# Two layer norms applied on ScalarE, and a plain row maximum as the normaliser of h

**Profiler page.** How to read it: one execution, slowest core, us unless ns; L and a number is a source line. 1 busy time by engine, 2 the same in 40 slices (tenths; PEclk the granted TensorE clock), 3 DMA queues, 4 the chain that set the end, 5 groups by cost and what they waited for, 6 DMA issues and landing times.

```text
span 4327.2 us, 99674 instructions
## 1 busy us (share of the span) xinstructions
PE 3723.6 (86%) x30756; PEld 2360.9 (55%) x30756; DVE 3614.5 (84%) x10322; ACT 2843.9 (66%) x4652; POOL 1930.9 (45%) x2326
## 2 busy tenths in 40 slices
PE   1688988989889898888999898898989989889886
PEld 0345555555555555555555555555555555555553
DVE  6668888888888888888888888888888888888875
ACT  2356666766667666666767676676666777676663
POOL 2324444444444444444444444444444444444423
PEclk9789999999999999999999999999999999999997
DMA  1111111111111111111111111111111111111110
GB/s 35 30 31 32 31 33 40 39 39 25 40 24 39 40 39 32 31 31 34 39 39 39 26 39 24 40 39 39 26 37 25 39 39 40 33 32 34 24 37 9
DMA packets 140813, 145.43 MB, mean 34 GB/s; under 512 B 22880, under 2 KB 123616, under 8 KB 140256
## 3 DMA queue, kind: packets, MB, share of 16 engines
q1 hardware_dynamic: 140256, 138.55, 14.5%
HBM read 87.10 MB, written 50.33 MB: 32 GB/s over the span
## 4 chain that ended last, share of the span: by engine, by line
PE 62%; DVE 12%; issue 11%; ACT 9%; POOL 4%; DMA 1%; DVEq 1%; ACTq 0%; SPq 0%; POOLq 0%
PE mix L675 12%; PE pv_bank L658 7%; PE mix L539 7%; PE g_bank L539 5%; PE s_bank L539 4%; PE s_bank L559 4%; PE s_bank L577 4%; PE trb L594 3%; PE tra L594 2%; PE g_bank L577 2%; PE u_bank L559 2%; PE u_bank L539 2%; ACT hT L789 2%; DVE s_max L997 2%; PE s_bank L578 1%
## 5 line engine op out<-in xcount | busy, mean ns | idle before, releaser
L997 DVE TENSOR_REDUCE s_max<-s_bank 128x1 f32<-128x256 f32 (+3 forms) x1280 | 559.2, 470 | 103.8 <-PE s_bank L560 98.6
L675 PE MATMUL mix<-wd_p,hT 128*128 128x256 f16 (+1 forms) x4608 | 633.3, 279 | 6.4 <-ACT hT L789 3.4
L483 POOL TENSOR_TENSOR rstd<-mean_var,cst 128x1 f32<-128x1 f32 x384 | 146.7, 382 | 1033.6 <-DVE mean_var L1099 887.6
L784 ACT ACTIVATE probs<-s_bank,cst 128x512 f32<-128x512 f32 x768 | 533.4, 695 | 102.3 <-PE s_bank L578 99.7
L675 PEld LDWEIGHTS mix<-wd_p,hT 128*128 128x128 f16 (+1 forms) x4608 | 415.3, 99 | 146.4 <-issue 60.4
L997 DVE TENSOR_REDUCE s_max<-u_bank 128x1 f32<-128x128 f32 (+2 forms) x768 | 368.6, 508 | 147.1 <-PE u_bank L560 146.6
L502 POOL TENSOR_TENSOR h_scaled<-h,h_rec 128x704 f32<-128x704 f32 x256 | 354.7, 1386 | 272.5 <-DVE h_rec L1062 271.8
L559 PE MATMUL s_bank<-k_rows,q_rows 66*128 66x256 f16 (+3 forms) x1280 | 349.2, 314 | 127.7 <-DVE h L1011 69.6
L490 POOL TENSOR_TENSOR h_parts<-h_q,h_mul_hi 128x704 f16<-128x704 f16 x256 | 364.1, 1422 | 203.6 <-DVE h_mul_lo L1130 203.6
L490 POOL TENSOR_TENSOR z_parts<-z_q,z_mul_hi 128x256 f16<-128x256 f16 x256 | 157.5, 615 | 576.1 <-DVE z_mul_lo L1047 576.1
L658 PE MATMUL pv_bank<-probs,v_aug 128*32 128x512 f32 (+3 forms) x4096 | 386.1, 449 | 32.2 <-issue 32.2
(11 more groups left out here) (199 smaller groups left out, 9995.6 us busy)
## 6 DMA issues: line engine op xcount, KB each, us to landing
q_rows<-bounce SPq DMA_DIRECT2D x256, 128.0 KB, 3.7
k_rows<-bounce SPq DMA_DIRECT2D x256, 128.0 KB, 3.7
x_in<-in_L_attn_x_dram SPq DMA_DIRECT2D x128, 128.0 KB, 2.0
bounce<-q_parts SPq DMA_DIRECT2D x64, 256.0 KB, 2.1
bounce<-k_parts SPq DMA_DIRECT2D x64, 256.0 KB, 2.1
out_dram<-y_out SPq DMA_DIRECT2D x128, 128.0 KB, 2.3
q_rows<-m_hi SPq DMA_DIRECT2D x256, 2.0 KB
q_rows<-m_lo SPq DMA_DIRECT2D x256, 2.0 KB
```

Source lines behind the costliest of these rows:

```text
L675: last = pe.matmul(mix[:, 0:D], hT[0:f_rows[c], n % 2, c, a, :], wd_p[0:f_rows[c], c, b, :], start=(c == 0 and p == 0), stop=(c == KF - 1 ...
L784: act.activation(probs[:, q % 4, u, :], (s2_bank, g_bank)[u % 2][:, :], ACT.Exp, scale=score_mul).then_inc(exp_done, 1)
L997: last = dve.tensor_reduce(s_max[:, n % 2, TILES * a + i:TILES * a + i + 1], (s1_bank, u_bank)[u % 2][:, at:at + (i + 1) * P], X_AXIS, ALU ...
```

**Old kernel.**

| | before |
|---|---|
| time, median of 3 runs | 4326.84 us (4325.94 to 4328.22) |
| span of the profiled execution | 4327.2 us |
| TensorE matmul (PE) | 3723.6 us busy, 86% |
| VectorE (DVE) | 3614.5 us, 84% |
| ScalarE (ACT) | 2843.9 us, 66% |
| GpSimd (POOL) | 1930.9 us, 45% |
| chain that ended last | PE 62%, DVE 12%, issue 11%, ACT 9%, POOL 4% |
| mean granted TensorE clock | 0.940 |

**Computes.**

```python
def _layernorm(x, axis=-1, eps=1e-05):
    m = jnp.mean(x, axis=axis, keepdims=True)
    v = jnp.var(x, axis=axis, keepdims=True)
    return (x - m) / jnp.sqrt(v + eps)

def fp4_quant_dequant(x):      # blocks of 16 along the last dim
    ...
    scale = jnp.max(jnp.abs(xb), axis=-1, keepdims=True) / 6.0
    scale = jnp.maximum(scale, jnp.float32(1e-12))
    xn = xb / scale
    idx = jnp.searchsorted(_MID, jnp.abs(xn))
    q = _GRID[idx] * jnp.sign(xn) * scale
    ...

def _L0_ffn_ref(x, w_gate, w_up, w_down):
    gate = fp4_linear(x, w_gate)          # 256 -> 704
    y = fp4_linear(x, w_up)
    h = jax.nn.silu(gate) * y
    return fp4_linear(h, w_down)          # 704 -> 256
...
x = x + 0.5 * _L0_ffn_ref(_layernorm(x), ...)
x = x + _L0_attn_ref(_layernorm(x), ...)
x = x + 0.5 * _L0_ffn_ref(_layernorm(x), ...)
```

**Change tried.** The mean subtraction and scaling of both norms move from VectorE (one tensor_scalar each) to ScalarE (one Identity activation each, with scale = rstd and bias = -mean * rstd). GpSimd computes the bias, with two more small instructions for each norm. VectorE waits for the finished z instead of the root, and no longer waits for the root of za.

In stage D the power of two that normalised the block scales of h is replaced by the largest scale of the row. The factors of two products (NUDGE on both reciprocals, 2^12 and the weights' undo factors) go into constants, and UP's undo factor is applied when h is formed. The instructions that took the exponent bits, multiplied by NUDGE (twice), built y_mul and cast h_mul are gone; h_mul_hi and h_mul_lo are computed from the scales directly. Allocations of the setup are cut from the diff.

```diff
@@ -45,6 +45,9 @@
 NUDGE = 1.0 - 2.0**-22
+SIXTH_UP = float(np.float32(SIXTH * (1.0 + 2.0**-22)))
+DOWN = SIXTH / SIXTH_UP
+H_LIFT = 2.0**12
 LIFT = 2.0**22
 LEAST = (1.0 + 2.0**-20) * LIFT
@@ -477,12 +483,15 @@
             pool.wait_ge(w_top, 1)
             pool.partition_all_reduce(wtop[:, :], wmax[:, 24:32], P, bass.bass_isa.ReduceOp.max).then_inc(w_topped, 1)
-            def root(slot, stats, added, rooted, n):
+            def root(slot, stats, added, rooted, shift, n):
                 pool.wait_ge(stats, (n + 1).value)
                 pool.tensor_tensor(rstd[:, slot, 0:1], mean_var[:, slot, 1:2], eps, ALU.add).then_inc(added, 1)
-                pool.wait_ge(added, (n + 1).value)
+                pool.tensor_scalar(rstd[:, slot, 3:4], mean_var[:, slot, 0:1], -1.0, 1.0, ALU.mult, ALU.mult).then_inc(added, 1)
+                pool.wait_ge(added, ((n + 1) * 2).value)
                 pool.tensor_tensor(rstd[:, slot, 1:2], rstd[:, slot, 0:1], neg_half, ALU.pow).then_inc(rooted, 1)
+                pool.wait_ge(rooted, (n + 1).value)
+                pool.tensor_tensor(rstd[:, slot, 2:3], rstd[:, slot, 3:4], rstd[:, slot, 1:2], ALU.mult).then_inc(shift, 1)
             def rescale(parts, q, muls, blocks, ready):
@@ -502,9 +511,9 @@
                     pool.tensor_tensor(by_block(h_scaled[:, :]), by_block(h[:, n % 2, :]), over_blocks(h_rec[:, 0:NBLK], NBLK),
                                        ALU.mult).then_inc(h_lifted, 1)
                 if st.has("A"):
-                    root(0, z_stats, z_eps, z_rstd, st.n("A"))
+                    root(0, z_stats, z_eps, z_rstd, z_shift, st.n("A"))
                 if st.has("N"):
-                    root(1, a_stats, a_eps, a_rstd, st.n("N"))
+                    root(1, a_stats, a_eps, a_rstd, a_shift, st.n("N"))
                 if st.has("D"):
                     pool.wait_ge(h_rounded, (st.n("D") + 1).value)
@@ -870,6 +879,10 @@
                     act.wait_ge(m_rows, (st.n("M") * 32).value)
                     act.wait_ge(trb_full, (st.n("trb", "M") + 1).value)
                     act.activation(m_hi[:, :], trb[0:2 * TILES, 0:P], ACT.Copy, scale=-1.0 / 256).then_inc(trb_hi, 1)
+                if st.has("A"):
+
+                    act.wait_ge(z_shift, (st.n("A") + 1).value)
+                    act.activation(z[:, :], source(st, st.s), ACT.Identity, bias=rstd[:, 0, 2:3], scale=rstd[:, 0, 1:2]).then_inc(z_done, 1)
                 silu_unit(st, 0)
                 if st.has("G"):
                     t = j - 4
@@ -882,6 +895,11 @@
                     act.wait_ge(pv_full, (st.n("PV") + 1).value)
                     act.activation(oT_un[:, :], pv_bank[:, :], ACT.Copy).then_inc(pv_taken, 1)
                 silu_unit(st, 1)
+                if st.has("N"):
+
+                    act.wait_ge(a_shift, (st.n("N") + 1).value)
+                    act.activation(za[:, st.number("N") % 2, :], x_mid[:, j - 3, :], ACT.Identity,
+                                   bias=rstd[:, 1, 2:3], scale=rstd[:, 1, 1:2]).then_inc(a_ready, 1)
                 qk_high(st, 0, 0)
                 qk_high(st, 1, 1)
                 vee(st, 1)
@@ -955,11 +973,11 @@
                 dve.tensor_scalar(w_scale[m], wrec[:, m:m + 1], up, None, ALU.mult)
                 last = dve.tensor_scalar(w_undo[m], wpow[:, m:m + 1], 1.0 / up, None, ALU.mult)
             setup.link(last)
-            dve.tensor_scalar(gate_undo, w_undo[4], 1.0, None, ALU.mult)
-            dve.tensor_scalar(h_floor, w_scale[5], 1e-12, None, ALU.mult)
+            dve.tensor_scalar(gate_undo, w_undo[4], DOWN, None, ALU.mult)
+            dve.tensor_scalar(h_floor, w_undo[6], 0.5 * 1e-12 / H_LIFT, None, ALU.mult)
             dve.tensor_scalar(score_mul, w_undo[0], w_undo[1], DH**-0.5, ALU.mult, ALU.mult)
             dve.tensor_scalar(o_undo, w_undo[2], w_undo[3], None, ALU.mult)
-            setup.link(dve.tensor_scalar(y_undo, w_undo[5], w_undo[6], 0.5 * 2.0**-12, ALU.mult, ALU.mult))
+            setup.link(dve.tensor_scalar(up_mul, w_undo[5], w_undo[6], 0.5 * DOWN * DOWN, ALU.mult, ALU.mult))
             dve.tensor_scalar(spare, w_undo[0], 1.0, None, ALU.mult).then_inc(w_all, 1)
             for u, (n, m, rows, cols, c, dst) in enumerate(w_turns):
                 dve.wait_ge(w_hi, u + 1)
@@ -1008,7 +1022,8 @@
                     g = st.n("C") * NCH + (u + 1)
                     dve.wait_ge(silu_done, g.value)
                     dve.wait_ge(up_full, g.value)
-                    dve.tensor_tensor(h[:, n % 2, u * CH:(u + 1) * CH], silu[:, u, :], (u_bank, s1_bank)[u][:, 0:CH], ALU.mult).then_inc(h_done, 1)
+                    dve.scalar_tensor_tensor(out=h[:, n % 2, u * CH:(u + 1) * CH], in0=(u_bank, s1_bank)[u][:, 0:CH], scalar=up_mul,
+                                             in1=silu[:, u, :], op0=ALU.mult, op1=ALU.mult).then_inc(h_done, 1)
             def qk_low(st, half, a):
                 name = "QK"[a] + str(half)
@@ -1026,10 +1041,11 @@
                     chain_of_b = Chain(chain_a, st.n("B") * A_LINKS, A_LINKS - 1)
                 if of_d:
                     nd = st.number("D")
+                    scales, peak = h_scale[:, nd % 2, 0:NBLK], h_scale[:, nd % 2, NBLK:NBLK + 1]
                     chain_of_d = Chain(chain_d, st.n("D") * D_LINKS)
                     dve.wait_ge(h_done, (st.n("D") * NCH + NCH).value)
-                    chain_of_d.add(dve.tensor_reduce(h_scale[:, 0:NBLK], by_block(h[:, nd % 2, :]), X_AXIS, ALU.max, apply_absolute_value=True))
+                    chain_of_d.add(dve.tensor_reduce(scales, by_block(h[:, nd % 2, :]), X_AXIS, ALU.max, apply_absolute_value=True))
                 maxima(st, 0)
                 if of_b:
@@ -1037,7 +1053,7 @@
                     chain_of_b.add(dve.scalar_tensor_tensor(out=z_lift[:, :], in0=z_abs[:, :], scalar=LEAST, in1=z_scaled[:, :], op0=ALU.max, op1=ALU.add))
                 if of_d:
                     chain_of_d.settle()
-                    chain_of_d.add(dve.tensor_scalar(h_scale[:, 0:NBLK], h_scale[:, 0:NBLK], SIXTH, h_floor, ALU.mult, ALU.max))
+                    chain_of_d.add(dve.tensor_scalar(scales, scales, SIXTH_UP / H_LIFT, h_floor, ALU.mult, ALU.max))
                 if of_b:
                     chain_of_b.settle()
@@ -1047,7 +1063,7 @@
                     dve.tensor_tensor(z_mul_lo[:, :], z_scale[:, :], z_mul_hi[:, :], ALU.subtract).then_inc(z_rounded, 1)
                 if of_d:
                     chain_of_d.settle()
-                    chain_of_d.add(dve.tensor_reduce(h_amax[:, :], h_scale[:, 0:NBLK], X_AXIS, ALU.max))
+                    chain_of_d.add(dve.tensor_reduce(peak, scales, X_AXIS, ALU.max))
                 maxima(st, 1)
                 if st.has("OP"):
                     t, par = j - 4, (i - 1) % 2
@@ -1057,13 +1073,11 @@
                                              op0=ALU.mult, op1=ALU.add).then_inc(mix_free, 1)
                 if of_d:
                     chain_of_d.settle()
-                    chain_of_d.link(dve.tensor_scalar(h_scale[:, NBLK:NBLK + 1].bitcast(U32), h_amax[:, :].bitcast(U32), EXPONENT, None, ALU.bitwise_and))
-                    chain_of_d.link(dve.reciprocal(h_rec[:, :], h_scale[:, :]))
-                    dve.tensor_scalar(h_rec[:, 0:NBLK], h_rec[:, 0:NBLK], NUDGE, None, ALU.mult).then_inc(h_recs, 1)
+                    dve.reciprocal(h_rec[:, :], h_scale[:, nd % 2, :]).then_inc(h_recs, 1)
                     dve.wait_ge(h_ready, (st.n("D") * 2).value)
-                    chain_of_d.add(dve.tensor_scalar(h_mul[:, :], h_scale[:, 0:NBLK], h_rec[:, NBLK:NBLK + 1], 2.0**12, ALU.mult, ALU.mult))
-                    dve.tensor_scalar(y_mul[:, nd % 2:nd % 2 + 1], h_scale[:, NBLK:NBLK + 1], y_undo, None, ALU.mult)
+                    dve.wait_ge(h_recs, (st.n("D") + 1).value)
+                    chain_of_d.add(dve.tensor_scalar(h_mul_hi[:, :], scales, h_rec[:, NBLK:NBLK + 1], None, ALU.mult))
                 qk_low(st, 0, 1)
                 qk_low(st, 1, 0)
                 maxima(st, 2)
@@ -1084,9 +1098,6 @@
                                       grid[:, :, :, 0:DH],
                                       o_rec[:, :, :].rearrange("p t (c o) -> p t c o", o=1).broadcast_to((P, TILES, 4, DH)),
                                       ALU.mult).then_inc(trb_free, 1)
-                if of_d:
-                    chain_of_d.settle()
-                    dve.tensor_scalar(h_mul_hi[:, :], h_mul[:, :], 1.0, None, ALU.mult)
                 if of_a:
                     chain_of_a.settle()
                 maxima(st, 4)
@@ -1094,7 +1105,7 @@
                     dve.wait_ge(h_lifted, (st.n("D") + 1).value)
                     dve.wait_ge(h_mag, (st.n("D") + 1).value)
-                    chain_of_d.add(dve.scalar_tensor_tensor(out=h_lift[:, :], in0=h_abs[:, :], scalar=LEAST, in1=h_scaled[:, :], op0=ALU.max, op1=ALU.add))
```

(47 more changed lines are left out.)

**Predicted.** The prediction took TensorE to bound 62% of the chain, with gains only in the tail from gate product to next exponential; about 0.2 us a step over 256 steps, about 50 us, gave 4280 us, range 4195 to 4365 us.

**Effect.** The kernel now needs 3.2% more time.

| | before | after |
|---|---|---|
| time, median | 4327.12 us (4325.94 to 4328.22, 4 runs) | 4463.81 us (4457.81 to 4470.24, 4 runs) |
| ratio to before | | 1.0319, 95% interval 1.0304 to 1.0334 |
| span of the profiled execution | 4327.2 us | 4466.3 us |
| mean granted TensorE clock | 0.940 | 0.939 |

The account below looks back on a forecast made before the run.

Parts of the forecast that it names:

- VectorE loses about 2.0 us of work a step: VectorE, every step: the change was to take away about 2.0 us of its work.
- Most of it lies where TensorE sets the pace: Most of VectorE's 2.0 us lies where TensorE bounds the step (62% of the chain), so only the tail counts.
- the late SiLU: ScalarE: z's Identity ahead of the 1.28 us SiLU table load moves both SiLUs back by 0.4 to 0.6 us.
- The gain of about 50 us: Whole kernel: 0.2 us saved a step over 256 steps, about 50 us.
- 1.9 us freed in an N step: N step's tail: VectorE's 0.45 us wait for the root and 1.46 us for za go; 0 to 0.3 us kept.
- two more GpSimd operations for each of two norms: GpSimd, ahead of h_parts: two more small operations for each norm, up to 0.75 us each, as a delay.
- The z Identity on ScalarE, 0.4 to 0.6 us: ScalarE, ahead of SiLU's table load: delay of 0.4 to 0.6 us, estimated from VectorE's 0.40 us for z.
- The other side, at 4400 us: GpSimd's four root operations at 0.75 us make 128 steps 0.7 us later: about 4400 us; slower by over 0.2%: 0.25.

**Why the prediction was wrong.**

**The outcome and its cause.** The forecast was 4280 us (4195 to 4365), 66% for faster; the kernel took 4463.8 us. The loss has one cause with two halves, the holding of one VectorE instruction and a ring of waits in which that time is paid for. The small multiplication h_mul_hi starts together with GpSimd's h_scaled and is held until that ends: 1388 ns against 240 ns before, 294 us over 256 steps. And the new place of the norm, on ScalarE ahead of SiLU's table load, closes a ring from step to step: h_scaled, VectorE's queue to bn_aggr, four GpSimd operations, z, table load, SiLU, the product h, the scales and parts of z, and h_scaled again. h_scaled stands on the chain that ended last in about 180 of 256 steps, and in one before. By an estimate, the 1.15 us that h_mul_hi is held, in 180 steps, come to 207 us. Releasing GpSimd only after h_mul_hi, with all else of the change kept, gave 4264.8 us, 199 us less. Moving z behind SiLU, with h_mul_hi still held 1383 ns, gave 4277.4 us, 186 us less. Either edit makes the change a gain over before, of 1.5% and 1.3%. The second edit keeps all GpSimd operations and ScalarE's load, which rules these out as the cause. The holding is not harmless without the ring, though: with the norms back on VectorE and h_mul_hi still held the kernel took 4389.1 us, and 4318.9 us with h_mul_hi moved, so it cost 70 us there. How it costs time in that kernel stays open.

**"VectorE loses about 2.0 us of work a step."** This is the step that failed first: the holding of h_mul_hi was put at nothing. The forecast counted the instructions that go and took the one that stays at its old duration. The trace after shows 0.59 us less a step, not 2.0; the held instruction accounts for 1.15 us of the 1.4 us that are missing. The 2.0 us was high even without it: with GpSimd released after h_mul_hi it was 1.45 us less, and the product h, now with a third operand, took 0.14 us a step more. The diff puts VectorE behind the very semaphore that releases GpSimd, where the old h_mul had slipped in 0.16 us ahead of h_scaled. A like sign stood in the profile before: za took 1439 ns at the mean (413 ns at the least) for work like z's 412 ns, and in the step read for the forecast it started 0.06 us behind GpSimd's h_parts. The forecast read that row as a cost that would go, and did not ask which other instruction would come to stand beside a GpSimd operation.

**"Most of it lies where TensorE sets the pace."** True before (TensorE 62% of the chain), not after (19%). This is the second step that failed. The forecast priced the late SiLU as a delay of 0.4 to 0.6 us inside one step, the duration of z alone. It did not see that the root, for which VectorE had waited 7.9 us in all ahead of z, would now hold up SiLU on ScalarE, so that VectorE's queue from h_scaled to bn_aggr came onto the path. ScalarE waited 191.0 us for the root, in 157 steps; with h_mul_hi moved back it was 99.0 us. VectorE's wait for SiLU went from 30.6 us to 322.1 us in all. That wait is a mark of the ring, not a cost by itself: with h_mul_hi moved back it was still 281.4 us in a kernel of 4282.9 us.

**The gain of about 50 us.** With the holding gone, the change gives 4264.8 or 4282.9 us, against 4329.8 and 4325.4 us of before beside them: 65 and 42 us. The size fits the kernel without that one fault, but that is in part luck: TensorE has 29% and 24% of the chain in those two kernels, not the 62% that the forecast built on, and its own terms do not add up to it. It set 1.9 us freed in an N step (a step in which za is computed too) against a SiLU later by 0.4 to 0.6 us and two more GpSimd operations for each of two norms at up to 0.75 us, and kept 0 to 0.3 us; at those prices the sum would be negative. What makes the gain up was not taken apart; the plain maximum and the constants alone give 0.2% (4318.9 us), the norms alone lose 0.6% (4347.8 us), and together they gain 1.1 to 1.5%. The granted clock was 0.964 and 0.952 in those two profiles against 0.940 before, but it was also 0.953 with the norms back on VectorE and h_mul_hi held, which took 4389.1 us; how much of the gain the clock accounts for stays open.

**The z Identity on ScalarE, 0.4 to 0.6 us.** It was estimated from VectorE's 0.40 us and measured 599 ns, the upper end. The Trainium skill, in "ScalarE: Activation LUTs", section "What ACT_TABLE_LOAD costs", gives 280 ns plus 0.833 ns an element with a bias by pointer and about 93 ns for a further pointer, which comes to an estimate of 586 ns for 256 elements; the trace agrees within 13 ns.

**The other side, at 4400 us.** That way had GpSimd's root operations at 0.75 us each making h_parts and the next step late. The root did come onto the path, but by holding up SiLU. GpSimd's two new operations took 192 and 386 ns at the mean, and the two old ones 312 and 551 ns. The price was too low because the held instruction was not in it.

**What to carry to other kernels.**

When VectorE and GpSimd are released by one event, look at what each does next: a short VectorE instruction can be held for the whole of a long GpSimd one, and issuing it just ahead of the release cost a quarter of a microsecond here instead. Before moving a step to a less busy engine, follow what that engine does behind it: an in-order queue hands the wait on, and a result that was hardly waited for (here the root, 7.9 us in all before and 191.0 us after) can come to hold up all that stands behind it. A chain in which the same pieces return once a step is a ring. Here a shorter piece in it (199 us) and a cut through it (186 us) helped about equally.

**What the runs showed of the hardware that was not expected.**

An identical instruction, 44 elements in one tensor_scalar from SBUF to SBUF, took 248 to 254 ns or 1383 to 1388 ns, by whether GpSimd's tensor_tensor was running when it began; in the step read that one had begun 0.02 us earlier. The GpSimd instruction took 1385 to 1388 ns in either case. The Trainium skill states this in "SBUF — State Buffer", section "Who interferes with whom": "Issue order, not op shape, decides who blocks." These runs agree for VectorE's side; no run here shows GpSimd held by so short an instruction.

GpSimd can be the one that is late, too. In the run with z behind SiLU, a GpSimd operation on one element a partition ran into VectorE's h_q, which has two inputs in SBUF:

```profile
2107.82 1.00 POOL L494 TENSOR_TENSOR rstd<-rstd 128x1 f32<-128x1 f32 x1
...
2107.92 0.85 DVE L1143 SCALAR_TENSOR_TENSOR h_q<-h_abs,h_lift 128x704 f16<-128x704 f32 x1
...
2109.86 0.19 POOL L494 TENSOR_TENSOR rstd<-rstd 128x1 f32<-128x1 f32 x1
```

The same operation took 1.00 us beside h_q, ending 0.05 us behind it, and 0.19 us two microseconds later. The same section of that page says that a VectorE instruction with two SBUF inputs contends with a GpSimd instruction that reads SBUF, which fits. But here GpSimd had started 0.10 us earlier by the trace and was still the one to be late, so the order of the recorded starts did not decide who was held. Why, no run shows.
